# Layer norm, decayed linear attention and a Hadamard feed-forward on eight cores: transposes by transfers instead of TensorE, and another order at the start

### Which function is being tuned?

```python
def attention(x, Wq, Wk, Wv, Wo, rms_w):            # 16 heads of 128, chunks of 128 rows
    q, k, v = x @ Wq, x @ Wk, x @ Wv                # by heads
    q, k = rotary(q), rotary(k)
    for each chunk i:                               # kv starts at zero
        inter = (q_i * q_decay) @ kv
        intra = ((q_i @ k_i.T) * dmask) @ v_i
        out_i = inter + intra
        kv = r ** 128 * kv + (k_i * k_decay).T @ v_i
    return rms_norm(out, rms_w) @ Wo

def ffn(x, W1, W2, W3):                             # 2048 -> 8192 -> 2048
    hidden = silu(x @ W1.T) * (x @ W3.T)
    return fwht(hidden) @ W2.T                      # fast Walsh-Hadamard transform, normalized

x = x + attention(layernorm(x), Wq, Wk, Wv, Wo, rms_w)
x = x + ffn(layernorm(x), W1, W2, W3)
```

### What was edited?

Transposes of the own normed rows, of Q, K and the output, and of the second norm's rows become transposing transfers, all issued by SyncE, from SBUF to SBUF. TensorE keeps the transposes of the chunks ahead alone (`turn_rows`). The output's weight of the RMS norm is multiplied in before the transpose, by VectorE straight from PSUM (`keep_o`, with tables `rms_rows`), which replaces ScalarE's copy and VectorE's product after the transpose. The constants, and later the reload of x and the store of the residual sum, are issued by ScalarE instead of SyncE. Weights of the next group are loaded one piece (a quarter of a block) a step. In the first group the K projections of chunks 0 to 2 go before the V projections of those chunks, and TensorE waits at the beginning for K's weight and the constants, then for V's weight. Waits and places in SBUF and PSUM follow. Cut to its core:

```diff
@@ SyncE
+        def turn_normed(tag, n, dst, tc, src):
+            e.wait_ge(s(f"{tag}_normed"), n + 1)
+            e.dma_start_transpose(out=dst[:, :].rearrange("p (k t) -> p k t", t=T)[:, :, tc * 128:(tc + 1) * 128],
+                                  in_=src[:, :]).then_inc(s(f"{tag}_placed{n % 2}"), 16)
+        def turn_x(n):
+            turn_normed("ln1", n, xln, n % 8, xn[n % 2])
+        def turn_qk(i):
+            g, m = i // 8, i % 8
+            if i:
+                e.wait_ge(s("scored"), i)
+                e.wait_ge(s("q_decayed"), i)
+            e.wait_ge(s("rotated"), turn_own(g, m, 0) + 1)
+            e.wait_ge(s("proj_act"), SCALAR_READ[own(g, m, 0)])
+            e.dma_start_transpose(out=qkT[:, 512:1024].rearrange("p (h t) -> p h t", h=4), in_=ktok[m % 2][:, :]
+                                  ).then_inc(s("qk_placed"), 16)
+            e.wait_ge(s("rotated"), turn_own(g, m, 1) + 1)
+            e.wait_ge(s("proj_act"), SCALAR_READ[own(g, m, 2)])
+            e.dma_start_transpose(out=qkT[:, 0:512].rearrange("p (h t) -> p h t", h=4), in_=qtok[:, :]
+                                  ).then_inc(s("qk_placed"), 16)
+        def turn_o(i):
+            e.wait_ge(s("o_copied"), i + 1)
+            at = i * 512
+            e.dma_start_transpose(out=OT[:, at:at + 512].rearrange("p (h t) -> p h t", h=4), in_=otok[:, :]
+                                  ).then_inc(s("o_placed"), 16)
+        for n in range(10):
             load_x(n)
-        for g in range(1, 4):
-            load_tables(g)
-        def load_x_again(t):
-            if t == 0:
-                e.wait_ge(s("proj_mm"), own(3, 7, 0) + 1)
-            elif t < 3:
-                e.wait_ge(s("proj_mm"), own(3, 7, 1) + 1)
-            elif t == 3:
-                e.wait_ge(s("proj_mm"), own(3, 7, 2) + 1)
-            else:
-                e.wait_ge(s(f"xp_stored{t % 4}"), 16 * (t // 4))
-                e.wait_ge(s("ln2_normed"), t - 3)
-            e.dma_start(out=xs[t % 4][:, :], in_=x_h.ap()[t * 128:(t + 1) * 128, :]).then_inc(s(f"x_again{t % 4}"), 16)
-        for t in range(4):
-            load_x_again(t)
+            if n == 6:
+                load_tables(0)
+        for n in range(8, 11):
+            turn_x(n)
+            load_x(n + 2)
+        for g in range(4):
+            for p in range(3):
+                if g and p == 0:
+                    turn_qk(8 * g - 1)
+                    turn_o(8 * g - 2)
+                if g and p == 2:
+                    turn_o(8 * g - 1)
+                    load_tables(g)
+            for m in range(8):
+                if m >= 1:
+                    turn_qk(8 * g + m - 1)
+                if m >= 2:
+                    turn_o(8 * g + m - 2)
+                if g == 0 and m < 5:
+                    turn_x(11 + m)
+                if g == 0 and m < 3:
+                    load_x(13 + m)
+        turn_qk(31)
+        turn_o(30)
+        turn_o(31)
         for t in range(8):
+            turn_normed("ln2", t, xln, t, xn2[t % 2])
@@ GpSimd (load_piece: one quarter of a block)
+        def load_next(g, x):
+            if g == 0 and 1 <= x <= 4:
+                load_piece(wq_h, 0, x - 1, WQ[0], "wq_landed")
+            if g and x < 4:
+                if x == 0:
+                    e.wait_ge(s("proj_mm"), own(g - 1, 7, 0) + 1)
+                load_piece(wq_h, g, x, WQ[g], "wq_landed")
+            first = 5 if g == 0 else 4
+            if x == first and g:
+                e.wait_ge(s("proj_mm"), own(g - 1, 7, 2) + 1)
+            if g < 3 and first <= x < first + 4:
+                load_piece(wk_h, g + 1, x - first, WK[g + 1], "wk_landed")
+            if g < 3 and first + 4 <= x < first + 8:
+                load_piece(wv_h, g + 1, x - first - 4, WV[g + 1], "wv_landed")
+            if g == 3 and 4 <= x < 8:
+                load_piece(wo_h, 2, x - 4, WO[2], "wo_landed2")
+            if g == 3 and 8 <= x < 12:
+                load_piece(wo_h, 3, x - 8, WO[3], "wo_landed3")
+            if g == 3 and x == 8:
+                e.wait_ge(s("proj_mm"), ahead(3, 7, 1) + 1)
+            if g == 3 and 8 <= x < 12:
+                load_piece(wo_h, 0, x - 8, WO[0], "wo_landed0")
+            if g == 3 and 12 <= x < 16:
+                load_piece(wo_h, 1, x - 12, WO[1], "wo_landed1")
...
-                if p == 0 and g:
-                    e.wait_ge(s("proj_mm"), own(g - 1, 7, 2) + 1)
-                    load_block(wq_h, g, WQ[g], "wq_landed")
-                if p == 3 and g == 0:
-                    load_block(wq_h, 0, WQ[0], "wq_landed")
-                if p == 2 and g == 3:
-                    load_block(wo_h, 2, WO[2], "wo_landed2")
-                    load_block(wo_h, 3, WO[3], "wo_landed3")
+                load_next(g, p)
                 if p >= 2:
                     e.wait_ge(s("state_mm"), 15 * g + p - 1)
                 elif g and p == 1:
...
@@ TensorE
+        e.wait_ge(s("consts_landed"), 16 * 8)
+        e.wait_ge(s("wk_landed"), 64)
+        for p in range(3):
+            turn_rows(p)
+            e.wait_ge(s("xa_placed"), 2 * (p + 1))
+            project(ahead(0, p, 0), lambda k: xlna[:, of_chunk(k, p)], WK[0])
+        e.wait_ge(s("wv_landed"), 64)
+        for p in range(3):
+            project(ahead(0, p, 1), lambda k: xlna[:, of_chunk(k, p)], WV[0])
+            if p == 0:
+                turn_rows(3)
+            else:
+                add_to_state(0, p - 1)
         for g in range(4):
-            for p in range(8):
+            for p in range(0 if g else 3, 8):
                 if g == 0:
-                    e.wait_ge(s("ln1_placed"), 2 * (p + 1))
+                    e.wait_ge(s("xa_placed"), 2 * (p + 1))
                 if p == 0:
                     e.wait_ge(s("wk_landed"), 64 * (g + 1))
                 project(ahead(g, p, 0), lambda k: xlna[:, of_chunk(k, p)], WK[g])
-                if g and p == 0:
-                    turn_qk(8 * g - 1)
-                    turn_o(8 * g - 2)
                 if g and p == 1:
                     attend(8 * g - 1)
-                if g and p == 2:
-                    turn_o(8 * g - 1)
                 if p:
                     add_to_state(g, p - 1)
+                if g == 0 and p < 7:
+                    turn_rows(p + 1)
                 if p == 0:
                     e.wait_ge(s("wv_landed"), 64 * (g + 1))
                 project(ahead(g, p, 1), lambda k: xlna[:, of_chunk(k, p)], WV[g])
                 if g and p == 0:
                     score(8 * g - 1)
-                if g == 0:
-                    turn_normed("ln1", p + 1, xn[(p + 1) % 2])
             for m in range(8):
                 i = 8 * g + m
                 if g == 0:
-                    e.wait_ge(s("ln1_placed"), 2 * (8 + m + 1))
+                    e.wait_ge(s(f"ln1_placed{m % 2}"), 16 * (m // 2 + 1))
                 project(own(g, m, 0), lambda k: xln[:, of_chunk(k, m)], WK[g])
                 if m == 0:
                     add_to_state(g, 7)
-                if m >= 1:
-                    turn_qk(i - 1)
-                if m >= 2:
-                    turn_o(i - 2)
                 project(own(g, m, 1), lambda k: xln[:, of_chunk(k, m)], WV[g])
                 if m >= 1:
                     score(i - 1)
-                if g == 0 and m < 7:
-                    if m >= 2:
-                        e.wait_ge(s("o_copied"), m - 1)
-                        e.wait_ge(s("o_placed"), m - 1)
-                    turn_normed("ln1", 9 + m, xn[(9 + m) % 2])
                 if m == 0:
                     e.wait_ge(s("wq_landed"), 64 * (g + 1))
                 project(own(g, m, 2), lambda k: xln[:, of_chunk(k, m)], WQ[g])
@@ -628,25 +654,13 @@
             for n in range(4):
                 if t == 0:
                     e.wait_ge(s(f"wo_landed{n}"), 64)
-                if n == 0 and t:
-                    e.wait_ge(s("o_placed"), 24 + t + 1)
-                elif n == 0:
-                    e.wait_ge(s("o_placed"), 25)
+                if n == 0:
+                    e.wait_ge(s("o_placed"), 16 * (24 + t + 1))
                 project(outward(t, n), lambda h: OT[:, o_cell(h, t)], WO[n])
-                if t == 0 and n == 0:
-                    turn_qk(31)
-                    turn_o(30)
                 if t == 0 and n == 1:
                     score(31)
                 if t == 0 and n == 2:
                     attend(31)
-                if t == 0 and n == 3:
-                    turn_o(31)
-                if t == 1 and n == 2:
-                    e.wait_ge(s("o_copied"), 32)
-                    e.wait_ge(s("o_placed"), 32)
-                if t and n == 2:
-                    turn_normed("ln2", t - 1, xn2[(t - 1) % 2])
...
@@ ScalarE
+        for dst, src in ((idents, id_h), (cosp, cosp_h), (sinp, sinp_h), (kds, kd_h), (r128s, r128_h),
+                         (cosm, cosm_h), (sinm, sinm_h), (H128s, H128_h)):
+            e.dma_start(out=dst[:, :], in_=src.ap()).then_inc(s("consts_landed"), 16)
```

(238 more changed lines are left out.)

26 lines of the change are left out of this document (1 added, 25 removed).

### What does the profiler show before the change?

How to read it: one execution, slowest core, us unless ns; L and a number is a source line. 1 busy time by engine, 2 the same in 40 slices (tenths; PEclk the granted TensorE clock), 3 DMA queues, 4 the chain that set the end, 5 groups by cost and what they waited for, 6 DMA issues and landing times.

```text
span 2186.2 us, 28517 instructions; the slowest of 8 cores (2180.0 to 2186.2 us)
## 1 busy us (share of the span) xinstructions
PE 2094.7 (96%) x10525; PEld 993.6 (45%) x10736; DVE 819.0 (37%) x1305; ACT 288.6 (13%) x434; POOL 263.4 (12%) x476
## 2 busy tenths in 40 slices
PE   2789999999999999999999999999999989999999
PEld 0444545445455444444444444444444434444444
DVE  2555334334345441121322124422312592344432
ACT  0223112112022111111111111111111000000000
POOL 0222233233332000000000000000000000000000
PEclk9999999999999999999999999999999999999999
DMA  7535204222743445444444444444444573656572
GB/s 174 136 106 108 49 11 68 49 42 37 125 78 97 136 116 107 77 76 70 76 73 74 77 77 70 76 77 70 76 77 70 151 213 100 211 170 213 164 220 79
DMA packets 62485, 222.67 MB, mean 102 GB/s; under 512 B 7568, under 2 KB 8080, under 8 KB 58256
## 3 DMA queue, kind: packets, MB, share of 16 engines
q0 software_dynamic: 27648, 100.68, 28.3%
q1 hardware_dynamic: 25488, 103.39, 15.0%
q10 hardware_dynamic: 9216, 16.78, 3.0%
HBM read 304.70 MB, written 16.78 MB: 147 GB/s over the span
## 4 chain that ended last, share of the span: by engine, by line
PE 93%; DMA 2%; DVE 2%; issue 2%; ACT 1%; SPq 0%; DVEq 0%; ACTq 0%
PE pP L507 29%; PE pl L698 20%; PE pg L689 20%; PE p L705 19%; DMA H128s<-H 1%; PE pX L516 1%; PE pg L677 1%; PE pg L676 1%; PE pA L574 1%; ACT xlna L760 1%; DMA w2land<-w_t 1%; SPq L380 0%; DVE mom L872 0%; PE pg L653 0%; PE pl L659 0%
## 5 line engine op out<-in xcount | busy, mean ns | idle before, releaser
L689 PE MATMUL pg<-xln,wb 128*128 128x512 bf16 x1976 | 443.0, 379 | 2.1
L698 PE MATMUL pl<-xln,wb 128*128 128x512 bf16 x1976 | 443.0, 379 | 2.1
L705 PE MATMUL p<-wb,hid 128*128 128x512 bf16 x1819 | 404.0, 381 | 11.8 <-DVE xln L1072 5.6
L1083 DVE TENSOR_TENSOR htmp<-gsil,pl 128x1024 bf16<-128x1024 bf16 x64 | 78.2, 1222 | 655.7 <-PE pl L698 643.7
L689 PEld LDWEIGHTS pg<-xln,wb 128*128 128x128 bf16 x2016 | 197.3, 98 | 237.9
L698 PEld LDWEIGHTS pl<-xln,wb 128*128 128x128 bf16 x2016 | 197.3, 98 | 237.8
L705 PEld LDWEIGHTS p<-wb,hid 128*128 128x128 bf16 x1856 | 181.6, 98 | 233.0 <-issue 18.0
L849 ACT ACTIVATE gsil<-pg 128x1024 bf16<-128x1024 f32 x64 | 65.6, 1024 | 771.1 <-PE pg L689 771.1
L1071 DVE TENSOR_TENSOR wb<-w2land 128x512 bf16<-128x512 f32 x128 | 88.6, 692 | 180.8 <-PE p L705 160.3
L1053 DVE TENSOR_TENSOR hid<-hid 128x1024 bf16<-128x1024 bf16 x160 | 110.5, 691 | 9.7 <-ACT hid L841 0.2
L1054 DVE TENSOR_TENSOR hid<-hid 128x1024 bf16<-128x1024 bf16 x160 | 109.9, 687 | 0.0
(11 more groups left out here) (108 smaller groups left out, 1816.0 us busy)
## 6 DMA issues: line engine op xcount, KB each, us to landing
wb<-w_t POOLq DMA_DIRECT2D x128, 512.0 KB, 6.2
w2land<-w_t SPq DMA_DIRECT2D x128, 512.0 KB, 4.2
xland<-xa SPq DMA_DIRECT2D x8, 1024.0 KB, 12.5
xland<-x SPq DMA_DIRECT2D x8, 1024.0 KB, 6.0
xs<-x SPq DMA_DIRECT2D x8, 1024.0 KB, 8.8
xp_s<-xs SPq DMA_DIRECT2D x8, 1024.0 KB, 5.9
xlna<-wo_t POOLq DMA_DIRECT2D x8, 512.0 KB, 17.0
xln<-xp_s ACTq DMA_DIRECT2D x16, 256.0 KB, 16.4
```

The lines of the kernel that those rows point to most:

```text
L689: mm = e.matmul(pg[par][:, HALF[half]], wb1[par][:, k * 128:(k + 1) * 128], xln[:, col(k, half)], start=(k == 0), stop=(k == 15))
L698: mm = e.matmul(pl[par][:, HALF[half]], wb3[par][:, k * 128:(k + 1) * 128], xln[:, col(k, half)], start=(k == 0), stop=(k == 15))
L705: return e.matmul(p8[tc][:, :], hid[:, hs:hs + 128], w2_tile(mblk, d, p), start=(at == 0), stop=(at == 63))
L1083: e.tensor_mul(htmp[par][:, :], gsil[par][:, :], pl[par][:, :]).then_inc(s("gated"), 1)
```

### What were the times without the change?

| | before |
|---|---|
| time, median of 3 runs | 2187.03 us (2186.76 to 2187.22) |
| the profiled execution's own time | 2187.87 us |
| its span, slowest of 8 cores | 2186.2 us |
| TensorE (PE) busy | 2094.7 us, 96% |
| VectorE (DVE), ScalarE (ACT), GpSimd (POOL) busy | 819.0, 288.6, 263.4 us |
| shares of the chain that ended last | PE 93%, DMA 2%, DVE 2%, issue 2%, ACT 1% |

### Did it help?

The edit cost 0.86% of the run time.

The changed kernel takes 2207.76 us in the median against 2186.99 us: a ratio of 1.0086, with a 95% interval of 1.0065 to 1.0107. It is slower by 21 us where 55 us less were forecast. The profiled execution took 2208.82 us, on a span of 2207.2 us; the cores, within 6 us of each other before, now lie between 2165.3 and 2207.2 us, and the slowest counts.

The account below looks back on a forecast made before the run. TensorE, busy for 96% of the span, was taken to bound the kernel. Savings of 21, 14 and 22 us, 57 in all, against 2 us of small waits gave 2132 us, expected between 2096 and 2210.

Parts of the forecast that it names:

- Transposes of Q, K and output leave TensorE, 21 us: In each of 32 steps of own rows, twelve transposes between two projections leave TensorE: 0.67 us each step, 21 us in all.
- Sixteen turns of normed rows leave TensorE, 14 us: Normed own rows and the second norm no longer pass through TensorE: 16 turns of 0.89 us, 14 us.
- The beginning gains 22 us: At the start, K's weight landing in the low twenties lets own rows begin near 97 us; 22 of 32 us counted.
- Small waits for Q, 2 us in all: TensorE's waits for transposing transfers of Q and the tight last chunk of the second norm were put at 2 us in all.
- The room of 5.5 us: Time a transposing transfer of Q has from issue to landing before its scores are due, after the next K and V projections.
- The way to the other side: Slower if each Q transfer takes 8.8 us: 3.3 us waiting in 32 steps, 106 us back, about 2236 us; slower's chance 0.24.

### Why was the prediction wrong?

The main cause of the slowdown is that the transposing transfers, in packets of some 240 B, and the small constants at the beginning wait behind long packets of x and weights on the same DMA engines. Undisturbed, a transposing transfer of 128 KB landed in 2.4 us; beside the reload of x (8 KB rows) and weights (4 KB) the last one of Q took 22.7 us, and one of 512 KB for the second norm took 34.8 us where 4.3 us was the least. With the same bytes in the same transfers, cut into rows of 2 KB and less, the kernel took 2171.9 us instead of 2207.8, while the kernel before became 4 us slower by the same cut, 2191.3 instead of 2187.1. That comparison shows the cause for the beginning, which on the slowest core won 12.0 us by it, and for the stages from the fourth group on, which won 29.5 us. It does not show it for the own rows of the first group: TensorE's waits for Q there, 15.1 us on the slowest core, stayed at 15.8 us with short rows. There Q's transfer stands in its queue behind a turn of 512 KB, a load of 1 MB and K's turn, which fits but was not tested.

Of the 76 us between forecast and measurement, some 25 lie before the own rows begin and some 50 in the stages with transposing transfers, by the stages of the slowest core.

The Trainium skill's page "DMA: Bandwidth & Descriptors", in "Queues, rings and completion order", says that each DMA engine goes round the queues it has work for and changes only between packets; the landings of Q's last transfer, 22.7 us beside long rows, 13.6 us with short rows of x alone and 10.1 us with short rows of the weights too, agree with going round. That page counts several descriptors to a packet, and no run here shows whether its packet is what the profile counts as one.

Point by point:

- **Transposes of Q, K and output leave TensorE, 21 us.** Right. An undisturbed step fell from 11.93 to 11.26 us; groups two and three gained 4.0 us each of the 5.4 that eight steps make, as one transfer of Q in each, issued just after a piece of the next V weight, landed after 5.7 to 5.8 us.
- **Sixteen turns of normed rows leave TensorE, 14 us.** They left it. On the core with the fewest waits the output projection took 112.6 us instead of 118.3, most of the 7 us that its half makes; on the slowest core it took 131.5 us.
- **The beginning gains 22 us.** This step failed. Own rows of the slowest core began at 132.8 us, 2.6 us later than before. K's weight was put in the low twenties as half the bytes; where TensorE waited for nothing else it began at 32 to 38 us. And here it waited until 44.8 us for the last constant all the same: issuing constants on another queue didn't bring them past long packets. With TensorE waiting for three constants alone at first, the kernel took 2197.8 us, 10 us less. The supply of x, for which 10 of 32 us had been set aside, took its part as well: the chain of the changed kernel stands 14.0 us on one load of x, and with the waits split the own rows still began at 113.7 to 122.0 us, where about 108 were forecast.
- **Small waits for Q, 2 us in all.** This is the step that cost most. The room of 5.5 us was nearly right (a transfer that landed after 5.7 us made TensorE wait 1.1 us, so it was about 4.8), but the transfer was priced without asking what else moves then. TensorE waited 39.7 us for Q in seven places and 12.6 us for the second norm, and behind the longest waits one projection ran at 1.2 GHz (granted clock 0.50), which cost some 2.6 us each.
- **The way to the other side** that was named, 8.8 us for every transfer of Q, had the right wait and the wrong pattern: not 3.3 us in each of 32 steps but up to 17.4 us in the seven with other traffic, most of it in the first group and the last step, and 12.6 us in the second norm.

Short rows leave 40 us between 2171.9 us and the forecast of 2132. By the stages of its slowest core, most of them lie in the first group: own rows begin 9.4 us earlier instead of 22, and take 113.9 us, 7 us more than before, where about 12 less were forecast. There x, weights and transposing transfers still run together (waits for Q of up to 10.9 us; the chain stands 10.8 us on one load of x). Which of them sets that pace wasn't tried.

### What carries over to other kernels?

Price a transfer that replaces work on an engine by what moves beside it, not by its undisturbed landing: here 2.4 us became 22.7. Ask as well what stands before it in its own queue. Where small-packet transfers have little room, cut the long rows beside them; it cost 4 us in a kernel that had no use for it and gave 36 us in the one that had. A constant that the first instruction waits for needs its neighbours' rows short, or a wait of its own; another queue alone did not help here.

### What did the runs show of the hardware?

The Trainium skill's page "Advanced Engine Details and Errata", in "X-Bar Transpose (TRN2)", calls transposing transfers as fast as regular ones and expects 350 to 400 GB/s. The first agrees here: at best a turn of 512 KB landed in 4.3 us, and the plain loads of 512 KB for the last product took 4.1 us in the median. The rate does not: undisturbed, 128 KB landed in 2.4 us, so the further 384 KB moved at about 207 GB/s, and the measurement decides for these sizes. The larger turns write pieces of 256 B that lie apart in each partition, the smaller ones do not, so the two differ in more than size.

The spread between cores was new as well: 6 us before, 42 us in the profiled execution of the changed kernel (33 and 12 us in two others), 15 us with short rows. Over the cores of that execution the last transfer of Q landed after 6.4 to 28.7 us; that they meet the long packets at different moments fits this, and the metric takes the worst core.
